# First layer of a four-layer graph network: lists, x and zero fills on other queues and in another order, row statistics moved into the first stage, read-back of four partial sums on VectorE and TensorE

**Trace summary.** How to read it: one execution, slowest core, us unless ns; L and a number is a source line. 1 busy time by engine, 2 the same in 40 slices (tenths; PEclk the granted TensorE clock), 3 DMA queues, 4 the chain that set the end, 5 groups by cost and what they waited for, 6 DMA issues and landing times. The chain is left out here.

```text
span 6012.5 us, 78467 instructions
## 1 busy us (share of the span) xinstructions
PE 3821.8 (64%) x15520; PEld 2952.7 (49%) x15521; DVE 2129.5 (35%) x5354; ACT 1891.3 (31%) x4708; POOL 3068.0 (51%) x2669
## 2 busy tenths in 40 slices
PE   0466666666646339999806666666656566665798
PEld 0345445555534328888604444455544444444665
DVE  2444444555466411111143222223432222236433
ACT  0222222222214102222214333333443333335422
POOL 0588888888860230000054777777257777771000
PEclk6777877888877569999958777888777778886699
DMA  6766666666660045555323333333033333330000
GB/s 235 166 87 88 88 88 88 88 87 87 82 188 2 35 157 184 185 184 187 123 85 96 102 102 103 102 102 102 29 110 103 102 102 102 101 99 2 12 21 20
DMA packets 406469, 605.02 MB, mean 101 GB/s; under 512 B 64274, under 2 KB 321595, under 8 KB 404868
## 3 DMA queue, kind: packets, MB, share of 16 engines
q0 software_dynamic: 197760, 334.66, 28.1%
q1 hardware_dynamic: 192082, 253.52, 12.9%
q10 hardware_dynamic: 16578, 16.33, 0.8%
HBM read 412.05 MB, written 192.77 MB: 101 GB/s over the span
## 5 line engine op out<-in xcount | busy, mean ns | idle before, releaser
L600 POOL DMA_INDIRECT T<-h_rows,segment_sum_idx x1568 | 1536.8, 980 | 682.0 <-issue 378.0
L636 PE MATMUL bank<-T 128*128 128x256 f32 x3904 | 1254.0, 486 | 788.7 <-PEq L65 788.4
L636 PEld LDWEIGHTS bank<-T 128*128 128x128 f32 x3904 | 926.2, 246 | 1116.1 <-issue 950.5
L350 POOL DMA_INDIRECT node_sums<-T,scattered_sum_idx x784 | 1226.3, 1564 | 324.9 <-issue 209.5
L616 ACT ACTIVATE T<-T,segment_sum_edge 128x256 f32<-128x256 f32 x1568 | 667.9, 496 | 1171.5 <-DMA T<-h_rows,segment_sum_idx 1171.5
L429 PE MATMUL bank<-X,T 128*128 x1952 | 640.6, 486 | 507.7 <-PEq L65 507.4
L429 PEld LDWEIGHTS bank<-X,T 128*128 128x128 f32 x1952 | 454.3, 245 | 610.7 <-issue 536.4
L663 DVE TENSOR_TENSOR A<-A,bank 128x256 f32 x488 | 205.2, 421 | 1104.6 <-DVEq L65 1104.6
L1627 POOL DMA_INDIRECT T<-ys_rows,combine_ring x100 | 99.0, 990 | 843.6 <-ACT combine_ring L1638 813.4
L423 PE MATMUL bank<-T 128*128 128x128 f32 x1952 | 313.5, 310 | 153.7 <-PEq L65 153.1
L463 DVE SCALAR_TENSOR_TENSOR T<-T,edges,scattered_sum_not_after 128x128 f32<-128x128 int16 x784 | 223.8, 348 | 517.8 <-DVEq L65 462.6
(11 more groups left out here) (260 smaller groups left out, 4534.8 us busy)
## 6 DMA issues: line engine op xcount, KB each, us to landing
T<-in_L_ffn_W SPq DMA_DIRECT2D x52, 1024.0 KB
A<-in_L_ffn_W SPq DMA_DIRECT2D x52, 1024.0 KB, 7.4
node_sums<-A SPq DMA_DIRECT2D x4, 6528.0 KB, 43.4
A<-node_sums SPq DMA_DIRECT2D x100, 256.0 KB, 3.6
T<-src_lanes SPq DMA_DIRECT2D x196, 128.0 KB, 3.4
T<-h_rows,segment_sum_idx POOLq DMA_INDIRECT x1568, 2.7
xs_rows<-T ACTq DMA_DIRECT2D x29, 512.0 KB
T<-xs_rows SPq DMA_DIRECT2D x52, 256.0 KB, 2.7
```

The lines of the kernel that those rows point to most:

```text
L350: pool.indirect_dma_start(c.sum_dram[j % COPIES], bass.IndirectOffsetOnAxis(ap=idx[:, h, j:j + 1], axis=0), msg[:, h * G + j, :], None, co ...
L600: pool.indirect_dma_start(msg[:, h * G + j, :], None, c.h_dram, bass.IndirectOffsetOnAxis(ap=idx[:, h, j:j + 1], axis=0)).then_inc(landed[ ...
L636: mm = pe.matmul(acc[s][:, 0:D], hot[:, s, j, :], msg[:, h * G + j, :], start=(j == 0), stop=(j == G - 1))
```

**Old kernel.**

| what | us |
|---|---|
| median of 3 runs | 6000.9 |
| lowest, highest of them | 5997.66, 6005.59 |
| the profiled execution: its own time | 6014.23 |
| the profiled execution: span of its trace | 6012.5 |

**Task.**

```python
msgs = edge_vals[:, None] * x[edge_col]
agg = jax.ops.segment_sum(msgs, edge_row, num_segments=n)
h = (1.0 + eps[0]) * x + agg
h = _bn_relu(h @ W1 + b1, g1, be1)
h = _bn_relu(h @ W2 + b2, g2, be2)
```

**Modification.**

`prepare`: x moves from SP's queue to ACT's, ahead of the parameters. The four fills move from SP's queue to POOL's, where they wait for all of x. SP loads the lists in the order dst, src, weight, each with a semaphore of its own, then eps, ranges, source numbers, `dst_ranges`, and then the first four lanes (`load_lane`, from the next stage). DVE's computation of `row_of` and `other`, the statistics and the subtraction of the means come here from `scattered_sum`; ACT subtracts in 34 tiles and DVE in 16. The turned lists lie in `c.A` now, since `c.T` receives the lanes.

`scattered_sum`: its start is gone with that, and `fill()` too. The loop is written for a number of copies and a rotation that may differ (`UN`, `LR`, `TAIL`); with the numbers as they stand (`UN` = `LR` = 4, `COPIES` = 4) the loop issues what it issued.

`summed_product`: a load takes two blocks (four pieces of 512 KB, three buffers), the weights are loaded after the first of them, POOL does nothing, DVE adds three of the four copies (two adds a block) and the scaled x, and PE adds the fourth while it turns: eight plain matmuls against the identity in place of four transposes. ACT copies from the bank instead of DVE.

`norm_product`: POOL sets a block of zeros and SP issues the two fills that ACT's `fill()` issued.

```diff
 def prepare(nc, c, a):
         @block.sync
+            for i in order:
+                e = a[names[i]]
+                sp.dma_start(raw[i][0:GR, 0:GE], e[0:GR * GE].rearrange("(r e) -> r e", e=GE)).then_inc(edges_in[i], 16)
...
-            sp.dma_start(c.X[0:REST, FULL, :], a["x"][FULL * P:N, :]).then_inc(c.x_in, 16)
-            sp.wait_ge(blank, 1)
-            for k in range(COPIES):
-                sp.dma_start(c.sum_dram[k].rearrange("(p n r) d -> p n (r d)", p=P, r=ZERO // D),
-                             zeros[:, None, :].to_broadcast([P, SUM_ROWS * D // P // ZERO, ZERO])).then_inc(c.blanked[k], 16)
             sp.dma_start(c.eps[:], a["L0_gnn_eps"][None, :].to_broadcast([P, 1])).then_inc(small_in, 16)
+            sp.wait_ge(range_ready, 1)
+            sp.dma_start(c.range_dram.rearrange("(h r w) -> r h w", h=2, r=GR), range_i[:]).then_inc(range_out, 16)
             sp.wait_ge(half_ready, 1)
             sp.dma_start(c.src_dram.rearrange("(h r e) -> r h e", h=2, r=GR),
                          src_half.rearrange("r (h e) -> r h e", h=2)).then_inc(half_out, 16)
             sp.wait_ge(range_out, 16)
             sp.dma_start(c.dst_ranges[:], c.range_dram[None, :].to_broadcast([P, NG * 2])).then_inc(range_in, 16)
+            sp.wait_ge(half_out, 16)
+            for h in range(RG):
+                load_lane(sp, c, h, h)
         @block.scalar
             act.wait_ge(pads, 2)
+            for half in range(2):
+                lo, hi = half * FULL // 2, (half + 1) * FULL // 2
+                act.dma_start(c.X[:, lo:hi, :],
+                              a["x"][lo * P:hi * P, :].rearrange("(t p) d -> p t d", p=P)).then_inc(x_in[half], 16)
+            act.dma_start(c.X[0:REST, FULL, :], a["x"][FULL * P:N, :]).then_inc(x_in[2], 16)
...
+            act.wait_ge(mean_ready[0], 1)
+            for t in early:
+                act.activation(c.X[:, t, :], c.X[:, t, :], ACT.Identity, bias=minus_mean[:, t:t + 1])
+            act.wait_ge(mean_ready[1], 1)
+            for t in late_act:
+                act.activation(c.X[:, t, :], c.X[:, t, :], ACT.Identity, bias=minus_mean[:, t:t + 1])
+            root(act, go, done, c.rstd)
         @block.gpsimd
+            for i in range(3):
+                pool.wait_ge(x_in[i], 16)
+            for k in range(COPIES):
+                pool.dma_start(c.sum_dram[k].rearrange("(p n r) d -> p n (r d)", p=P, r=ZERO // D),
+                               zeros[:, None, :].to_broadcast([P, SUM_ROWS * D // P // ZERO, ZERO])).then_inc(c.blanked[k], 16)
         @block.vector
+            dve.wait_ge(x_in[0], 16)
+            means(early, 0)
             dve.wait_ge(par_turned, 2)
             dve.tensor_copy(c.pcol[:], c.ps[PARAM_BANK][:, 0:2 * P]).then_inc(cols, 1)
+            dve.wait_ge(x_in[1], 16)
+            dve.wait_ge(x_in[2], 16)
+            means(late, 1)
+            finish_stats(dve, go, done, c, v)
+def load_lane(eng, c, g, h):
+    eng.dma_start(lanes_of(c, h), c.src_dram[bass.ds(g * GE, GE)][None, :].to_broadcast([P, GE])).then_inc(c.lane_in[h], 16)
 def scattered_sum(nc, c):
-            total = fill()
             in_order(act, ahead_of, now)
-            act.wait_ge(filled, total)
 def summed_product(nc, c, w_dram, bias, gamma, beta):
-        @block.gpsimd
...
-                for k in range(0, COPIES, 2):
-                    ins = pool.tensor_tensor(p[:, k, :], p[:, k, :], p[:, k + 1, :], ALU.add)
+                for k in range(1, COPIES - 1):
+                    chain(dve, dve.tensor_tensor(p[:, 0, :], p[:, 0, :], p[:, k, :], ALU.add), v)
+                        pe.matmul(at, row[s][:, q, k * P:(k + 1) * P], c.ident[:], start=True, stop=False)
+                        mm = pe.matmul(at, last[:, q * D + k * P:q * D + (k + 1) * P], c.ident[:], start=False, stop=True)
 def norm_product(nc, c, w_dram, bias, gamma, beta):
+            sp.dma_start(c.xs_dram.rearrange("(p n r) d -> p n (r d)", p=P, r=share),
+                         zeros[:, None, :].to_broadcast([P, XS_ROWS // P // share, share * D])).then_inc(filled, 16)
+            sp.wait_ge(filled, 32)
```

More of the change, by code:

```diff
@@ L140, in run @@
         cols, record_out = sem("cols"), sem("record_out")
+        go, done, mean_ready = sem("go"), sem("done"), pair(sem, "mean_ready")
+        early, late = range(0, FULL // 2), range(FULL // 2, NB)
+        late_act = late[-10:]
         @block.sync
@@ L214, in _ @@
             pe.wait_ge(consts, 1)
-            for i in range(3):
-                pe.wait_ge(floats, i + 1)
+            for n, i in enumerate(order):
+                pe.wait_ge(floats, n + 1)
                 for h in range(2):
@@ L251, in _ @@
             take(dve, list_copied, 6)
+            dve.wait_ge(floats, 3)
+            dve.wait_ge(consts, 5)
+            dve.wait_ge(range_in, 16)
+            row_of, other = c.row_of, c.other
+            local = c.edges[:, DST, :].rearrange("p (g t) -> p g t", t=G)
+            first = c.dst_ranges[:].rearrange("p (g w) -> p g w", w=2)[:, :, 0]
+            tt(c.not_after[:], c.ones[:], c.upper[:], ALU.subtract).then_inc(v, 1)
+            dve.tensor_copy(hi_i, c.edges[:, SRC, :]).then_inc(v, 1)
@@ new lines, in _ @@
+            ts(first_node[:], first, float(P), None, ALU.mult).then_inc(v, 1)
+            ts(row_of, c.edges[:, SRC, :], float(NB), None, ALU.mult).then_inc(v, 1)
+            take(dve, v, 4)
+            ts(hi_i, hi_i, P.bit_length() - 1, None, ALU.logical_shift_right).then_inc(v, 1)
+            tt(local, local, bcast(first_node[:], G), ALU.subtract).then_inc(v, 1)
+            take(dve, v, 2)
+            chain(dve, dve.scalar_tensor_tensor(row_of, hi_i, float(1 - P * NB), row_of, ALU.mult, ALU.add), v)
@@ new lines, in _, with means @@
+            dve.wait_ge(spare_made, 1)
+            chain(dve, ts(other, row_of, -1.0, spare[:, 0:1], ALU.mult, ALU.add), v)
+            def means(tiles, n):
+                at = slice(tiles[0], tiles[-1] + 1)
+                for t in tiles:
+                    stat_tile(dve, c, t)
+                dve.drain().then_inc(v, 1)
+                take(dve, v)
+                chain(dve, tt(minus_mean[:, at], st[:, at, 1], st[:, at, 4], ALU.add), v)
+                chain(dve, ts(minus_mean[:, at], minus_mean[:, at], -0.5, None, ALU.mult), v)
+                dve.sem_inc(mean_ready[n], 1)
@@ L835, in store @@
                 act.sem_inc(stored, 1)
-            blocks(act, store)
+            copy(0)
+            for j in range(NJ):
+                if j + 1 < NJ:
+                    copy(j + 1)
+                store(j)
             root_affine(act, c, go, done)
@@ L851, in _ @@
             pe.wait_ge(w_in, 16)
-            ahead(pe, turn_rows, product)
+            turn_sum(0)
+            for j in range(NJ):
+                if j + 1 < NJ:
+                    turn_sum(j + 1)
+                product(j)
         @block.vector
@@ L975, in run, with _ @@
         normed, prod, out_free = sem("normed"), pair(sem, "prod"), pair(sem, "out_free")
+        blank, filled = sem("blank"), sem("filled")
+        share = 29
+        zeros = flat(c.A)[:, 0:share * D]
+        @block.gpsimd
+        def _(pool):
+            pool.memset(zeros, 0.0).then_inc(blank, 1)
         @block.sync
@@ L1844, in build @@
         c.dst_ranges = sb("dst_ranges", [P, NG * 2], I32)
-        c.x_in = nc.alloc_semaphore("x_in")
+        c.row_of, c.other = flat(c.A)[:, 0:EPT], flat(c.A)[:, EPT:2 * EPT]
+        c.not_after, c.blank = sb("not_after", [P, P]), sb("blank", [P, 32], BF16)
+        c.lane_in = [nc.alloc_semaphore(f"lane_in{h}") for h in range(UN)]
         c.blanked = [nc.alloc_semaphore(f"blanked{k}") for k in range(COPIES)]
```

349 lines of the change are left out of this document (162 added, 187 removed).

**After the run.** The kernel now needs 1.6% less time.

The changed kernel takes 5903.1 us (median of four runs, 5899.7 to 5908.4) against 6001.4 us of the kernel before beside it (four runs, 5997.7 to 6005.6): a ratio of 0.9837, 95% interval 0.982 to 0.9854, 98 us less. Forecast were 5914 us, within 5884 to 5955, so the sign, the size and the range held. Its two terms did not hold equally well: the first add came 69.9 us earlier (74 forecast), the read-back became 29.0 us shorter (13 forecast, 24 at most).

What follows compares the result with a forecast made beforehand. POOL's add loop bounds up to the read-back, so its first add's time counts, then the read-back. Gains 74 + 13 + 0 = 87 us give 5927 against the profiled 6014.2, 5914 against the median 6000.9; range 5884 to 5955.

Steps and rivals of the forecast that it cites:

- The fills' end: `prepare`: the zero fills hardly move, x landed at 50 and the last fill at 117 us, bounds 111 and 122.
- VectorE's part: `prepare`: lists at 48, then conversion, statistics and centring, done at about 92, some 25 us unspent under the fills.
- What ends `prepare`: SP's wait for the experts' columns, tiny runs starved behind fill pieces, ends the stage at 122 us, bounds 92 and 125.
- The first rival: `prepare`: the experts' columns pass between the fills; first-add gain 99 us, time 5889; chance 0.23.
- From there to the first add: Start of `scattered_sum`: 6.4 us to PE's matrices plus 7.9 to POOL's add, 14.3 us, first add at 136.3.
- Term 1: Start to first add in `scattered_sum`: from 210.6 to 136.3 us, 74 us saved, 71 to 80 in the forecast's own range.
- Term 2: Read-back (`summed_product`): TensorE becomes the bound at 4.1 us a block, 13 us saved, bounds 5 and 24.
- the case of 0.82: Read-back: TensorE's clock stays at 0.82, a block takes 5.0 us, the read-back's gain becomes -9, time 5936; chance 0.06.
- the fourth rival: Read-back stays at 1.2 GHz, products of 3.78 us, 7.9 a block; no difference, 6009 us; chance 0.04.
- Term 3: `norm_product`: the moved fills, 16.2 MB, end near 1872 us under products that run to 1876; 0 us.
- The second: `prepare`: fills starve weights or ranges that DVE needs; first add 174, gain 36 us, time 5952; chance 0.16.
- The third: `prepare`: POOL's processor writes the fills' descriptors; with 1 KB rows first add at 368, time 6145; chance 0.06.

Runs made afterwards that it cites:

- less for TensorE: The changed kernel with the fourth copy not turned on TensorE and so left out of the read-back's sum; ran once, 5914.9 us.
- less for VectorE: The changed kernel with one of VectorE's two read-back additions left out, so the third copy is missing from the sum; ran once, 5905.8 us.

**Why the prediction was right, and where it was not.**

**The fills' end.** Forecast 117, came 120.7. x landed at 54.2 where 50 was taken; the fills' own time (64.2 us at the last) was near that of the earlier trace rows, 65.5.

**VectorE's part.** Forecast to end at 92, ended at 85.2: the lists were there at 44.2, not 48. That it lies under the fills unspent was right.

**What ends `prepare`.** Forecast 122 by SyncE's columns; the next stage's first comparison came at 125.4. The columns do wait as the prediction reckoned: one run for one large piece, 64 by 110.5 where it had said 70 by 117, and the rest once the fills have run dry. The Trainium skill (DMA: Bandwidth & Descriptors, Queues, rings and completion order) has an engine go round the queues by packets of typically 9 to 17 descriptors. That the queues take turns agrees with the runs (0.72 us a run beside pieces of 17 KB, 0.29 where the trace counts packets of 6 KB). How many descriptors go in one turn no run here shows: by the pace, turns of equal length on both queues would look alike.

But the step was incomplete. GpSimd's drain holds the same end, which no row of before could show, since there the fills were SyncE's. The columns are the last to end, as forecast (66.6 + 56.3 = 122.9, the drain 121.0), but without them the drain would have held the stage all the same. So the forecast came out by a cause that is not needed for it. The first rival, to which 0.23 went, could not have come true in this kernel: with the columns gone altogether the time is 5901, not 5889.

**From there to the first add.** Forecast 14.3, measured 140.75 - 125.35 = 15.4. Term 1 as a whole 74, measured 69.9.

**Term 2.** The step that failed is TensorE's share of a block and with it the bound. 4.1 us were put together from the earlier trace rows (four matmuls of the shape 1.16 us) and a product of 1.9 to 1.99. Both were too long for a dense stream. The eight instructions of such a group, standing alone, take 1.13 us with less for TensorE too; with less for VectorE the sixteen of a dense block stand 0.111 us apart, 1.78 from the first to the product (1681.64 to 1683.42) where 2.1 to 2.3 was taken, and the next turning follows the product's start by 1.73. Together that is 3.51. VectorE's period was forecast at 3.7 and is 3.67; so the bound that the prediction gave for this case (24 us of gain) was the better value. The stage then is 10.6 us to the first turning (1605.3 to 1615.9, 11 forecast) and 25 blocks in 92.3, 102.9 in all. Against the forecast of 117.5 that is 10 for the blocks and the 4 that the low clock was to add. The low clock is there at the start, behind 53 us in which TensorE idles:

```profile
1616.00:1622.50 6.50, 6.50 (x32) 6.50 (x33) 5.10 (x9) 0.58 (x1) 0.00 (x0) 0.53 1.03 410
```

The first 28 instructions of the turning stand 0.22 us apart (1615.95 to 1622.06), which costs TensorE 3 us. But VectorE, the bound, goes on meanwhile and waits only 1.2 us for the first product (before 1625.71), so that little of it reaches the end.

**The clock.** 1.00 in the read-back from the first product on, as forecast; the case of 0.82 and the fourth rival (products of 3.78 us) fell. With the old read-back behind the new front it was 0.86 (1630 to 1740). Whether the missing transposes or the denser stream make the difference, no run separates.

**Term 3.** Forecast 0. `norm_product` takes 59.5 us after 60.5; its fill goes out at 1721.0 and lands 38.6 us later, before the last products at 1767.

**The other rivals.** The second (the fills starve what VectorE needs) is a real mechanism, as the kernel without the wait for x shows, and it is that wait which keeps it out: the lists had landed ten microseconds before the fills began. The third (GpSimd pays for every piece) is refuted twice, by the issues of about 1 us and by the 0.4 ns for each further piece.

**The sum.** 87 became 98.9, and the time 5903 in place of 5914. That it fell within 5900 to 5928 is in part luck: each term lies outside its own bounds, the first below (69.9 against 71 to 80), the second above (29.0 against 5 to 24), and the two misses go opposite ways.

**What to carry to other kernels.**

Before a wait is costed, list everything that stands at the same meeting of engines. Here the stage's end waited for GpSimd's drain too, and with GpSimd issuing the fills the drain brought their landing with it. Two holds of the same length hide each other; test them in a square, not one by one. Look for the drain among the records of the block's last line: here it stood there with its length. And take the price of an instruction in a dense stream from the densest stream in the trace: a short group took 1.13 us here for what a dense stream does in 0.89.

**What the runs showed of the hardware.**

A GpSimd that has issued fills and then drains at a stage's end holds all engines until they have landed: the drain took 64.4 us, where it took 0.043 in the kernel in which SyncE issued them. With the columns gone SyncE stood 55.4 us at line 91 and VectorE, the last with work, waited 36.9 for its next; without the drain as well it waited 1.8.

A queue of tiny runs beside a queue of large pieces moves at about one run for one packet (as the trace counts them) of the other on each engine: 0.72 us a run beside pieces of 17 KB, 0.29 beside two of 3 KB. Issued at 126.5, after the fills had landed (the kernel that issues them at once), the same three transfers took 2.8 to 4.7 us each.

GpSimd's issue of the same indirect transfer differs from kernel to kernel by about 1%. The gathers, which no edit touches, have a median of 946 to 949 ns in eleven kernels and 957 in one; with 1568 of them that makes 13 us, more than many an edit. The adds take 1550 or 1551 ns in the two kernels with the loop code of before and 1542 or 1543 in the ten with the new one. The cause is open.
